# Mamba stage of a fused block: C rows ahead of the sum over states, B rows three pairs ahead

### What does this kernel compute?

```python
def _mamba_layer(x, in_w, cw, cb, xp_w, dt_w, dt_b, A_log, Dskip, out_w):
    xz = jnp.einsum('btd,ed->bte', x, in_w)
    xc, z = jnp.split(xz, 2, axis=-1)
    conv = sum((xpad[:, k:k + Tlen, :] * cw[:, k] for k in range(D_CONV))) + cb
    u = jax.nn.silu(conv)
    x_dbl = jnp.einsum('btd,ed->bte', u, xp_w)
    dt, Bm, Cm = jnp.split(x_dbl, [DT_RANK, DT_RANK + D_STATE], axis=-1)
    dt = jax.nn.softplus(jnp.einsum('btr,dr->btd', dt, dt_w) + dt_b)
    A = -jnp.exp(A_log)
    def step(h, inp):
        dA = jnp.exp(dt_t[:, :, None] * A)
        h = dA * h + (dt_t * u_t)[:, :, None] * B_t[:, None, :]
        y = jnp.einsum('bdn,bn->bd', h, C_t)
    y = ys.transpose(1, 0, 2) + u * Dskip
    y = y * jax.nn.silu(z)
    return jnp.einsum('bti,oi->bto', y, out_w)
...
x = x + mamba(layernorm(x))         # two layers, 16 states, inner width 256
x = x + moe_ffn(layernorm(x))       # 8 experts, top 2
x = x + attention(layernorm(x))     # 16 heads, ALiBi, causal
x = x + moe_ffn(layernorm(x))
```

### What does the change do?

On TensorE, `pe_rep_c(g)` now stands before `pe_nsum(g - 1)` and no longer behind it. `pe_rep_b` runs three pairs ahead, also over the end of a unit; before, it ran two ahead inside a unit, and the first two pairs of the next unit were spread after its last pair. `b_rows` has four buffers where it had two, and the copy waits for the drive of four pairs ago. Side steps of the stage have new places.

```diff
         ("m", 1): (
-                   (0.5, "pe_out", 0), (2.5, "pe_xT", 2), (3, "pe_conv", 2, 0), (3.5, "pe_conv", 2, 1),
-                   (4, "pe_z", 2), (4.5, "pe_xp", 2), (5, "pe_dt", 2),),
+                   (0, "pe_out", 0), (2, "pe_xT", 2), (3, "pe_conv", 2, 0), (3, "pe_conv", 2, 1), (3, "pe_z", 2),
+                   (4, "pe_xp", 2), (4.5, "pe_dt", 2),),
...
-        ("m", 1): ((1.25, "act_split", 3), (2.5, "act_xT", 2), (4.25, "act_silu", 2), (5, "act_bc", 2),
-                   (5.25, "act_softplus", 2), (6.25, "act_split", 4),),
+        ("m", 1): ((1.25, "act_split", 3), (2.5, "act_xT", 2), (4.25, "act_silu", 2), (4.5, "act_bc", 2),
+                   (5.25, "act_softplus", 2), (6.25, "act_split", 4), (7.25, "act_split", 5),),
...
-        ("m", 1): ((0.5, "dve_yg", 0), (1.25, "dve_post", 0), (2, "dve_stream", 0), (5.25, "dve_bc", 2),
+        ("m", 1): ((0.25, "dve_yg", 0), (1, "dve_post", 0), (2.25, "dve_stream", 0), (5, "dve_bc", 2),
                    (6, "dve_dt", 2),),
...
-        ("m", 1): ((1.5, "pool_post", 0), (1.5, "pool_lo_split", 3), (3.5, "pool_residual", 1),
-                   (6.5, "pool_lo_split", 4), (7.5, "pool_dtu", 2),),
+        ("m", 1): ((0.5, "pool_residual", 1), (0.5, "pool_lo_split", 2), (2.5, "pool_post", 0),
+                   (3.5, "pool_lo_split", 3), (7.5, "pool_dtu", 2),),
...
-            bsb = sbm("b_rows", [P, 2, 2, C])
+            bsb = sbm("b_rows", [P, 4, 2, C])
...
         def act_copy_b(e, g):
             e.wait_ge(repb_done, g + 1)
-            wait(e, drive_done, g - 1)
-            e.activation(bsb[:, g % 2].rearrange("p n t -> p (n t)"), PB[:], ACT.Copy).then_inc(bcopy_done, 1)
+            wait(e, drive_done, g - 3)
+            e.activation(bsb[:, g % 4].rearrange("p n t -> p (n t)"), PB[:], ACT.Copy).then_inc(bcopy_done, 1)
...
             pe_rep_b(e, 0)
-            pe_rep_c(e, 0)
-            pe_rep_b(e, 1)
             for g in range(UNITS * PAIRS):
                 k, j = divmod(g, PAIRS)
-                if j < PAIRS - 2:
-                    pe_rep_b(e, g + 2)
                 h.run(e, M(k), j - 0.5)
+                pe_rep_c(e, g)
                 if g:
                     pe_nsum(e, g - 1)
-                    pe_rep_c(e, g)
+                for ahead in ((1, 2, 3) if g == 0 else (3,)):
+                    if g + ahead <= LAST_G:
+                        pe_rep_b(e, g + ahead)
                 h.run(e, M(k), j)
-                if j == PAIRS - 1 and g < LAST_G:
-                    pe_rep_b(e, g + 1)
-                    pe_rep_b(e, g + 2)
             pe_nsum(e, LAST_G)
...
             for g in range(UNITS * PAIRS):
                 k, j = divmod(g, PAIRS)
-                if j < PAIRS - 2:
-                    act_copy_b(e, g + 2)
                 h.run(e, M(k), j)
                 for q in (2 * g + 3, 2 * g + 4):
                     if q < UNITS * NS:
                         act_decay(e, q)
                     h.run(e, M(k), j + (0.25 if q % 2 else 0.5))
-                if j == PAIRS - 1 and g < LAST_G:
-                    act_copy_b(e, g + 1)
-                    act_copy_b(e, g + 2)
+                if g + 3 <= LAST_G:
+                    act_copy_b(e, g + 3)
```

More of the change, by code:

```diff
@@ L147 @@
         ("f", 0): ((0, "pe_out", 3), (3, "pe_fx", 1), (4, "pe_logits", 1), (6, "pe_ct", 1),),
-        ("m", 0): ((2.5, "pe_xT", 1), (3, "pe_conv", 1, 0), (3.5, "pe_conv", 1, 1), (4, "pe_z", 1),
-                   (4.5, "pe_xp", 1), (5, "pe_dt", 1),),
-        ("m", 1): ((0.5, "pe_out", 0), (2.5, "pe_xT", 2), (3, "pe_conv", 2, 0), (3.5, "pe_conv", 2, 1),
-                   (4, "pe_z", 2), (4.5, "pe_xp", 2), (5, "pe_dt", 2),),
-        ("m", 2): ((0.5, "pe_out", 1), (2.5, "pe_xT", 3), (3, "pe_conv", 3, 0), (3.5, "pe_conv", 3, 1),
-                   (4, "pe_z", 3), (4.5, "pe_xp", 3), (5, "pe_dt", 3),),
-        ("m", 3): ((0.5, "pe_out", 2), (4, "pe_fx", 0), (4.5, "pe_logits", 0), (6, "pe_ct", 0),),
+        ("m", 0): ((2, "pe_xT", 1), (3, "pe_conv", 1, 0), (3, "pe_conv", 1, 1), (3, "pe_z", 1), (4, "pe_xp", 1),
+                   (4.5, "pe_dt", 1),),
+        ("m", 1): ((0, "pe_out", 0), (2, "pe_xT", 2), (3, "pe_conv", 2, 0), (3, "pe_conv", 2, 1), (3, "pe_z", 2),
+                   (4, "pe_xp", 2), (4.5, "pe_dt", 2),),
+        ("m", 2): ((0, "pe_out", 1), (2, "pe_xT", 3), (3, "pe_conv", 3, 0), (3, "pe_conv", 3, 1), (3, "pe_z", 3),
+                   (4, "pe_xp", 3), (4.5, "pe_dt", 3),),
+        ("m", 3): ((0, "pe_out", 2), (4, "pe_fx", 0), (5, "pe_logits", 0), (6, "pe_ct", 0),),
         ("f", 1): ((2, "pe_yt", 0), (4, "pe_ax", 0), (5, "pe_qk", 0, 0), (5, "pe_qk", 0, 1), (7, "pe_qk", 0, 2),
@@ L169 @@
                    (9, "act_bias", 0, 2), (10, "act_bias", 2, 2),),
-        ("m", 0): ((0.25, "act_split", 0), (1.25, "act_split", 1), (2.5, "act_xT", 1), (3.25, "act_split", 2),
-                   (4.25, "act_silu", 1), (5, "act_bc", 1), (5.25, "act_softplus", 1), (7, "act_a0", 1),),
-        ("m", 1): ((1.25, "act_split", 3), (2.5, "act_xT", 2), (4.25, "act_silu", 2), (5, "act_bc", 2),
-                   (5.25, "act_softplus", 2), (6.25, "act_split", 4),),
[L174 to L177, removed]
+        ("m", 0): ((0.25, "act_split", 0), (1.25, "act_split", 1), (2.5, "act_xT", 1), (4.25, "act_silu", 1),
+                   (4.5, "act_bc", 1), (5.25, "act_softplus", 1), (6.25, "act_split", 2), (7.5, "act_a0", 1),),
+        ("m", 1): ((1.25, "act_split", 3), (2.5, "act_xT", 2), (4.25, "act_silu", 2), (4.5, "act_bc", 2),
+                   (5.25, "act_softplus", 2), (6.25, "act_split", 4), (7.25, "act_split", 5),),
+        ("m", 2): ((1.25, "act_split", 6), (2.5, "act_xT", 3), (4.25, "act_silu", 3), (4.5, "act_bc", 3),
+                   (5.25, "act_softplus", 3), (6.25, "act_split", 7), (7.25, "act_split", 8), (7.5, "act_a0", 3),),
+        ("m", 3): ((1.25, "act_split", 9), (4.25, "act_split", 10), (4.5, "act_fx", 0), (6, "act_route", 0),
+                   (7, "act_cc", 0),),
         ("f", 1): ((0, "act_bias", 4, 2), (1, "act_bias", 6, 2), (2, "act_out", 0), (2, "act_bias", 8, 2),
@@ L194 @@
                    (8, "dve_cc", 1), (10, "dve_att_weights"),),
-        ("m", 0): ((0.5, "dve_ln_in", 1), (1.25, "dve_ln_in_out", 1), (5.25, "dve_bc", 1), (6, "dve_dt", 1),),
-        ("m", 1): ((0.5, "dve_yg", 0), (1.25, "dve_post", 0), (2, "dve_stream", 0), (5.25, "dve_bc", 2),
+        ("m", 0): ((0.5, "dve_ln_in", 1), (1.25, "dve_ln_in_out", 1), (5, "dve_bc", 1), (6, "dve_dt", 1),),
+        ("m", 1): ((0.25, "dve_yg", 0), (1, "dve_post", 0), (2.25, "dve_stream", 0), (5, "dve_bc", 2),
                    (6, "dve_dt", 2),),
-        ("m", 2): ((0.5, "dve_yg", 1), (1.25, "dve_post", 1), (2, "dve_stream", 1), (5.25, "dve_bc", 3),
+        ("m", 2): ((0.25, "dve_yg", 1), (1, "dve_post", 1), (2.25, "dve_stream", 1), (5, "dve_bc", 3),
                    (6, "dve_dt", 3),),
-        ("m", 3): ((0.5, "dve_yg", 2), (1.25, "dve_post", 2), (2, "dve_stream", 2), (2.5, "dve_ffn_norm", 0),
-                   (3.5, "dve_ffn_normed", 0), (4.5, "dve_fx", 0), (5, "dve_route_a", 0), (5.5, "dve_route_b", 0),
-                   (7, "dve_cc", 0),),
+        ("m", 3): ((0.25, "dve_yg", 2), (1, "dve_post", 2), (2.25, "dve_stream", 2), (2.5, "dve_ffn_norm", 0),
+                   (4, "dve_ffn_normed", 0), (5, "dve_fx", 0), (5.5, "dve_route_a", 0), (6.25, "dve_route_b", 0),
+                   (7.25, "dve_cc", 0),),
         ("f", 1): ((2, "dve_ffn_add", 0), (2, "dve_att_norm", 0), (3, "dve_att_normed", 0), (4, "dve_ax", 0),
@@ L223 @@
                    (10, "pool_mask", 4, 4),),
-        ("m", 0): ((0.5, "pool_ln_in", 1), (0.5, "pool_lo_split", 0), (1.5, "pool_residual", 0),
-                   (1.5, "pool_lo_split", 1), (2.5, "pool_tap_weights", 1), (3.5, "pool_lo_split", 2),
-                   (6.5, "pool_a0", 1), (7.5, "pool_dtu", 1),),
-        ("m", 1): ((1.5, "pool_post", 0), (1.5, "pool_lo_split", 3), (3.5, "pool_residual", 1),
-                   (6.5, "pool_lo_split", 4), (7.5, "pool_dtu", 2),),
[L229 to L232, removed]
+        ("m", 0): ((0.5, "pool_residual", 0), (1.5, "pool_ln_in", 1), (2.5, "pool_lo_split", 0),
+                   (3.5, "pool_tap_weights", 1), (3.5, "pool_lo_split", 1), (7.5, "pool_a0", 1),
+                   (7.5, "pool_dtu", 1),),
+        ("m", 1): ((0.5, "pool_residual", 1), (0.5, "pool_lo_split", 2), (2.5, "pool_post", 0),
+                   (3.5, "pool_lo_split", 3), (7.5, "pool_dtu", 2),),
+        ("m", 2): ((0.5, "pool_lo_split", 4), (1.5, "pool_lo_split", 5), (2.5, "pool_post", 1),
+                   (3.5, "pool_lo_split", 6), (4.5, "pool_residual", 2), (7.5, "pool_a0", 3), (7.5, "pool_dtu", 3),),
+        ("m", 3): ((0.5, "pool_lo_split", 7), (1.5, "pool_lo_split", 8), (2.5, "pool_post", 2),
+                   (3.5, "pool_lo_split", 9), (3.5, "pool_ffn_norm", 0), (4.5, "pool_residual", 3),
                    (6.5, "pool_lo_split", 10),),
@@ L610, in pool_drive @@
```

(5 more changed lines are left out.)

### What did one profiled run look like?

The page is one execution under the profiler, slowest core; times in us unless marked ns, Lnnn a source line. Parts: engine busy times, 40 slices in busy tenths (PEclk is TensorE's granted clock), DMA queues, the critical chain, the costliest instruction groups (busy, mean ns, idle before and its releaser), DMA issues. The chain is left out here.

```text
span 476.8 us, 6111 instructions; the slowest of 8 cores (466.9 to 476.8 us)
## 1 busy us (share of the span) xinstructions
PE 373.2 (78%) x2016; PEld 268.6 (56%) x2016; DVE 282.3 (59%) x584; ACT 242.4 (51%) x535; POOL 199.6 (42%) x190
## 2 busy tenths in 40 slices
PE   0955887859566966556579977989999999879996
PEld 0743443526233633223269877955665766779995
DVE  0216547765679466678476654754544488568662
ACT  0364465446455654434124864554654478644553
POOL 2135763593449344665335555632100000053554
PEclk9976786679879987967799987975555699998998
DMA  8401110010101010110011000000000000000000
GB/s 127 167 1 33 34 34 0 0 35 0 33 0 34 1 33 1 33 33 1 0 41 60 2 0 2 0 0 2 1 1 1 1 2 2 1 1 0 1 14 11
DMA packets 4593, 8.87 MB, mean 19 GB/s; under 512 B 457, under 2 KB 1993, under 8 KB 4562
## 3 DMA queue, kind: packets, MB, share of 16 engines
q1 hardware_dynamic: 4562, 8.49, 6.8%
HBM read 8.22 MB, written 0.26 MB: 18 GB/s over the span
## 5 line engine op out<-in xcount | busy, mean ns | idle before, releaser
L560 PE MATMUL bank<-state_c,ident 128*128 128x512 f32 x128 | 90.5, 840 | 42.7 <-DVE state_c L634 42.7
L626 DVE TENSOR_TENSOR_SCAN drive_then_state<-bank,drive_then_state 128x512 f32<-128x512 f32 x64 | 75.4, 1211 | 42.3 <-POOL drive_then_state L616 21.6
L905 POOL TENSOR_TENSOR hidden_lo<-hidden,hidden_hi 128x512 fp32r<-128x512 f32 x44 | 57.0, 1298 | 92.4 <-ACT hidden_hi L884 92.4
L581 ACT ACTIVATE bank<-dt,a_neg 128x255 f32<-128x255 f32 x128 | 55.8, 468 | 40.2 <-DVE drive_then_state L626 39.8
L560 PEld LDWEIGHTS bank<-state_c,ident 128*128 128x128 f32 x128 | 29.1, 248 | 71.1 <-DVE state_c L634 48.3
L537 PE MATMUL bank<-bc_split,row_select 128*128 128x256 f32 x128 | 49.3, 488 | 21.4 <-ACT b_rows L570 21.4
L537 PEld LDWEIGHTS bank<-bc_split,row_select 128*128 128x128 f32 x128 | 27.3, 240 | 48.7 <-ACT b_rows L570 24.6
L821 PE MATMUL bank<-ffn_xT_hi,ffn_w_hi 128*128 128x256 f32 x176 | 53.2, 302 | 0.0
L822 PE MATMUL bank<-ffn_xT_hi,ffn_w_lo 128*128 128x256 f32 x176 | 51.2, 291 | 0.0
L823 PE MATMUL bank<-ffn_xT_lo,ffn_w_hi 128*128 128x256 f32 x176 | 51.1, 290 | 0.0
L884 ACT ACTIVATE hidden_hi<-hidden 128x512 fp32r<-128x512 f32 x44 | 27.8, 632 | 41.4 <-PE bank L840 41.2
(11 more groups left out here) (175 smaller groups left out, 720.9 us busy)
## 6 DMA issues: line engine op xcount, KB each, us to landing
ffn_w_raw<-in_wffn SPq DMA_DIRECT2D x11, 384.0 KB, 3.2
w_in_taps<-in_taps SPq DMA_DIRECT2D x2, 512.0 KB, 9.0
w_in<-in_win SPq DMA_DIRECT2D x2, 256.0 KB, 7.4
probs<-in_wqk SPq DMA_DIRECT2D x1, 512.0 KB, 3.7
row_params<-in_rows SPq DMA_DIRECT2D x1, 396.0 KB
stream<-in_x SPq DMA_DIRECT2D x2, 128.0 KB, 5.3
w_out<-in_wout SPq DMA_DIRECT2D x1, 256.0 KB
probs<-in_rel SPq DMA_DIRECT2D x1, 256.0 KB, 3.7
```

Of the source, the lines that this page charges most:

```text
L560: m = e.matmul(Y[:], ident[:], hc[:, g % 2, i, :], start=(j == 0 and i == 0), stop=(j == PAIRS - 1 and i == 1))
L581: m = e.activation(DECAY[q % 3][:, hh * C + 1:(hh + 1) * C], dt[:, k % 2, hh, 1:], ACT.Exp, scale=aneg[:, n:n + 1])
L626: e.tensor_tensor_scan(row_, DECAY[q % 3][:], row_, 0.0, ALU.mult, ALU.add).then_inc(scan_done, 1)
L905: e.tensor_tensor(hl[:, g % 2, :], hf[:, g % 3, :], f32(hh_[:, g % 2, :]), ALU.subtract).then_inc(lo_done, 1)
```

### What were the times without the change?

| | before |
|---|---|
| median of 3 runs | 476.36 us (475.65 to 484.25) |
| the profiled execution | 478.62 us |
| span of its slowest core (core 7) | 476.8 us |
| granted TensorE clock of that core | 0.818 |
| TensorE busy | 373.2 us (78%) |
| VectorE busy | 282.3 us (59%) |
| ScalarE busy | 242.4 us (51%) |
| GpSimd busy | 199.6 us (42%) |
| first and last scan of the Mamba stage start at | 35.0 and 232.8 us |

### What happened to the run time?

Run time went down by 9.0%.

| | before | after |
|---|---|---|
| median | 477.01 us (475.65 to 484.25, 4 runs) | 433.28 us (432.00 to 435.49, 4 runs) |
| ratio, 95% interval | | 0.9097 (0.9042 to 0.9151) |
| spans of the cores | 466.9 to 476.8 us | 424.8 to 433.7 us |
| first to last scan, median core | 197.8 us | 160.3 us |
| behind the last scan's start, median core | 241.5 us | 235.8 us |

A forecast was written before the change was run, and what follows sets the result against it. It took VectorE standing still between scans in the Mamba stage, where no engine is full, as what costs time; 24 + 8 - 6 - 3 = 23 us, all on the path, gave 454 us, range 442 to 470.

The forecast's parts named there:

- The first term that failed: VectorE's scans wait 42.1 us for GpSimd's drive; B rows three pairs ahead and later places take away an estimated 24.
- C rows, 8 of 14 us: VectorE's multiplication with C waits 14.3 us for C rows behind the sum; moving them ahead of it saves 8.
- losses of 6 us at the gate: Gate of Y follows one scan, not two, so VectorE waits some 2 us more at each of three unit ends.
- 3 us at the low halves: Low halves of B and C, where VectorE already waits 8.5 us, stand one scan earlier: another 3 us lost.
- The low clock as a bound against more: On TensorE, with one pair's sum at 3.78 us at low clock, total work sets the pace and order no longer matters.
- The way to a slower kernel: Low clock in more of the stage, plus 4 to 5 us waits at seven gate and low-half places: 482 us; slower 0.06.

### Why was the prediction right in direction and too small?

The forecast was 454 us with a range of 442 to 470; measured were 433.28. It reckoned with 23 us where 43.1 were to be had (476.36 to 433.28). On the slowest cores its four terms, counted from the first to the last scan, came out so: less waiting for GpSimd's drive 31.3 us where it had 24, less waiting for C rows 7.1 where it had 8, more waiting at the gate 0 where it had 6, more at the low halves of B and C 0 where it had 3. That is 38.4 us for its 23. So the direction and the place of the gain were right, and the sizes of the first, third and fourth term failed.

**Main cause of the outcome.** Most of GpSimd's side steps no longer stand before its drive product (dt*u times the B rows, which VectorE's scans need) while they wait for VectorE and ScalarE. With GpSimd's list of side steps and the weight splits that release it put back, and everything else changed, the stretch from first to last scan rose from 160.3 to 200.6 us (197.8 before the change), and VectorE's waits for the drive from 10.8 to 50.9 us. With only the new places of the side steps put into the kernel before, those waits fell from 41.7 to 12.5 us and the time from 476.08 to 462.96 us; the rest of the gain came only when the C rows and the B rows were moved too. The engines work through their lists in order: one product whose inputs were there at 87.66 us started at 96.95, behind a layer norm step that waited 3.74 us and a weight split. The Trainium skill's page "PSUM — Partial Sum Buffer", section "Engine vs sequencer instructions", says that the queues of ScalarE, VectorE and GpSimd are strict first in, first out; by that rule a product behind a waiting side step waits with it, and the trace agrees (B rows copied at 87.66 us, product at 96.95).

**The first term that failed: the drive waits, 24 of 42 us.** The mechanism was named, late B rows and side steps side by side, but it was mis-sized. The waits fell by 31.3 us (42.1 to 10.8 on the slowest cores); 4.0 of what is left is the first scan's, and 6.8 stand where GpSimd still waits for a side step of ScalarE, the first decays of a unit. The prediction gave the unit's end, with 4.95 us of GpSimd waiting for B rows, the same rank as the side steps. It was the lesser: with the B rows ahead alone the waits fell from 41.7 to 35.2 us, with the places alone to 12.5.

**C rows, 8 of 14 us: right as a net figure.** They fell by 7.1 us (14.3 to 7.2). What lay beneath was larger. With the new places alone these waits doubled on the median core, from 13.9 to 26.7 us, as VectorE now came sooner to them; in the changed kernel with the C rows put behind the sum again they are 22.4 us, and the stretch is 7.2 us longer. The prediction priced the reordering against the kernel before, where it is worth nothing by itself (478.12 us against 476.08 us of the kernel before run beside it), and not against the kernel that the other parts leave.

**The other two terms that failed: losses of 6 us at the gate and 3 us at the low halves, which did not come.** The low halves' wait (VectorE standing for the low parts of B and C of the next unit) went from 8.5 to 8.1 us on the median core. Their place is one scan earlier, but ScalarE's step stands earlier too and no longer behind a copy of B rows. With the new places alone the wait was 11.2 us, so the 3 us were real there; with the B rows put back as before in the changed kernel it is 16.4 us and the stretch 12.4 us longer (172.7). So the B rows three pairs ahead paid for this loss, by a way that the prediction did not have. The gate's wait (VectorE standing for the finished sum in Y) went from 0.9 to 1.2 us on the median core. At two of the three unit ends on the slowest core VectorE had just waited for the drive, and the sum was finished meanwhile; at the third it waited 1.48 us:

```profile
69.59 1.22 DVE L626 TENSOR_TENSOR_SCAN drive_then_state<-bank,drive_then_state 128x512 f32<-128x512 f32 x1 [3.00 <-POOL drive_then_state L616]
70.73 0.67 DVE L640 TENSOR_TENSOR y_gated<-bank,silu_z 128x512 f32<-128x512 f32 x1
...
111.65 0.69 DVE L640 TENSOR_TENSOR y_gated<-bank,silu_z 128x512 f32<-128x512 f32 x1 [1.48 <-PE bank L560]
...
154.80 1.22 DVE L626 TENSOR_TENSOR_SCAN drive_then_state<-bank,drive_then_state 128x512 f32<-128x512 f32 x1 [3.77 <-POOL drive_then_state L616]
155.94 0.67 DVE L640 TENSOR_TENSOR y_gated<-bank,silu_z 128x512 f32<-128x512 f32 x1
```

Two waits at one place overlap and are not to be added.

**The low clock as a bound against more: wrong.** The prediction said that with the sum at 3.78 us the order on TensorE no longer matters. A pair of the changed kernel on core 3, with the clock mostly at its low level (granted 0.50 to 0.73 in these 4 us):

```profile
101.14 0.78 PE L537 MATMUL bank<-bc_split,row_select 128*128 128x256 f32 x2
...
101.72 3.32 PE L560 MATMUL bank<-state_c,ident 128*128 128x512 f32 x4
...
102.94 1.22 DVE L634 TENSOR_TENSOR state_c<-drive_then_state,bank 128x1024 f32<-128x1024 f32 x1
```

The multiply starts at 102.94 us while the sum still runs (until 105.04), and waits for nothing. Before, the multiply behind the sum of 3.78 us waited 2.05 us for its C rows:

```profile
83.18 1.22 DVE L634 TENSOR_TENSOR state_c<-drive_then_state,bank 128x1024 f32<-128x1024 f32 x1 [2.05 <-PE bank L537]
```

TensorE was busy for 124.38 us of 163 after the change, and cores with the clock at 0.80 and at 0.88 took the same 160 us from first to last scan, so its total work did not set the pace. What a low clock over the whole stage would do, no run shows.

**The way to a slower kernel: its 482 us do not add up.** The prediction let about 30 us of loss at the gate and the low halves meet the gain. Against its gains of 24 + 8 = 32 us that loss leaves a time near 475 us, and no term is given for the rest. The loss itself did not come.

**Terms left out.** The low part of the expert input waited 2.6 us before and 0.6 after. Behind the last scan the median core took 5.7 us less, the slowest 0.7. On core 3 most of it is the first expert stage: in 55 us of it the granted clock was 0.89 before and 0.97 after, and TensorE got through 349 and 379 matmuls in 47.56 and 47.74 busy us. No run tells what set that clock, so these 5.7 us have no shown cause.

By rows, then, on the slowest cores from first to last scan: 31.3 + 7.1 + 2.0 + 0.4 = 40.8 us less of waits (the 0.4 is the wait for dt, 1.5 to 1.1), less the 3.6 us by which VectorE's busy time rose, is 37.2; the stretch shortened by 36.4 us (197.8 to 161.4), so 0.8 us are not assigned.

### What carries over to other kernels?

Before moving buffers or a hot chain, read what the feeding engine itself waits for: if those are side steps and not its main input, their places in its list come first, and a deeper buffer only brings it sooner to the same step. Put a side step behind the main work of the pair after the one in which its releaser runs. Parts of such a change are not to be priced one by one: here the new places gave 13 us alone, the B rows 4 and the C rows -2, and the three together 43, because each wait that falls uncovers the next; and the first part to test is the one without which the others give nothing.

### What did the runs show of the hardware that was not expected?

A small step of VectorE can last as long as the GpSimd product beside it. The last step of the layer norm (L684) on 128x128 elements took, before and after, at least / median / most:

```profile
L684 DVE SCALAR_TENSOR_TENSOR mamba_stream<-post_normed,ln_out_rstd,mamba_residual x4: 346/346/2442, 96.4 to 146.6; 128x128 f32<-128x128 f32 x4
```

```profile
L684 DVE SCALAR_TENSOR_TENSOR mamba_stream<-post_normed,ln_out_rstd,mamba_residual x4: 325/1120/2445, 79.7 to 120.8; 128x128 f32<-128x128 f32 x4
```

One of them and GpSimd's work beside it, after the change:

```profile
79.05 2.36 POOL L614 TENSOR_TENSOR drive_then_state<-dtu,b_rows 128x1024 f32<-128x1024 f32 x1
79.66 2.16 DVE L684 SCALAR_TENSOR_TENSOR mamba_stream<-post_normed,ln_out_rstd,mamba_residual 128x128 f32<-128x128 f32 x2
```

The first of the two steps lasts 1.90 us of the 2.16; it starts during the product and ends at 81.56 us, 0.15 us behind the product's end at 81.41. The others that started during a product ended about 0.15 us behind its end as well. The Trainium skill's page "SBUF — State Buffer", section "SBUF: two separate sides", says that VectorE and GpSimd share a pair of ports that one of them holds for a whole instruction, among others when VectorE reads two inputs from that memory; the trace agrees, as the step took 0.33 to 0.35 us when no product was under way at its start and 1.90 to 2.45 us when one was. The scans and the multiplications with C read one of their inputs from the accumulator banks and show nothing of it: 1211 and 1209 ns, 1219 and 1221 ns. Summed over the stage on the slowest cores, before and after, this step cost 3.9 and 7.5 us (six of each) and the scaling steps of the layer norms (L139) 3.3 and 4.1 us (four of each): 4.4 us more, by sums in which consecutive instructions overlap a little. That core of the kernel before is one of the two where such meetings are rarest: over the eight cores the two kinds of step took 7.2 to 11.2 us before (median 9.4) and 11.6 to 11.7 after, so on the median core the change made them 2.2 us dearer.

The clock decides the stage less than the waits did. From first to last scan the granted clock of the median core was 0.80 before, with TensorE idle for 199 - 136 = 63 us of the stage on the slowest core, and 0.86 after, with 163 - 124 = 39 us idle. A sum over states (four matmul instructions) took 3.78 us at the low level and 1.98 us at the high one; the Trainium skill's page "TensorE: Matmul & The Clock Gate", section "What's actually happening", gives the two levels as 1.2 and 2.4 GHz, and the trace agrees (3.78 / 1.98 = 1.9). In the changed kernel cores at 0.80 and 0.88 have stretches of 159.8 and 160.2 us (cores 0 and 2). And at like clocks the gain is there in full: four cores of the kernel before at 0.81 to 0.82 took 192.7 to 197.8 us, and the two of the changed kernel at 0.80 and 0.82 took 159.8 and 161.4.
